# Pass 1 by terms, and the tail strip's transfers and operands in other shapes

**Trace summary.** How to read it: one execution, slowest core, us unless ns; L and a number is a source line. 1 busy time by engine, 2 the same in 40 slices (tenths; PEclk the granted TensorE clock), 3 DMA queues, 4 the chain that set the end, 5 groups by cost and what they waited for, 6 DMA issues and landing times.

```text
span 183.2 us, 2130 instructions
## 1 busy us (share of the span) xinstructions
PE 170.2 (93%) x780; PEld 139.6 (76%) x780; DVE 101.6 (55%) x206; ACT 50.8 (28%) x70; POOL 20.0 (11%) x40
## 2 busy tenths in 40 slices
PE   6999996999997999999999999999999999999920
PEld 6967875888885888777778888888888888888910
DVE  0588889996598239274154636527446365253330
ACT  2134433332433239173161221113112211100000
POOL 2102224431131000000000101001011010010110
PEclk9999999999999999999999999999999999999995
DMA  5999999999943800004011022220311120100100
GB/s 174 343 418 417 414 405 407 356 206 271 376 117 74 281 1 2 0 0 91 0 33 35 0 68 107 57 93 26 112 61 57 67 80 0 57 34 26 57 3 30
DMA packets 8826, 24.53 MB, mean 134 GB/s; under 512 B 1090, under 2 KB 1346, under 8 KB 8816
## 3 DMA queue, kind: packets, MB, share of 16 engines
q1 hardware_dynamic: 8816, 24.40, 39.5%
HBM read 20.21 MB, written 2.77 MB: 125 GB/s over the span
## 4 chain that ended last, share of the span: by engine, by line
PE 60%; DMA 16%; issue 8%; DVE 6%; SPq 2%; ACT 2%; POOL 1%; POOLq 0%; DVEq 0%
PE bank L558 18%; PE bank L554 18%; PE bank L555 18%; DMA AT<-in_adjt 16%; PE bank L564 3%; PE bank L563 3%; ACT w_hi L349 1%; DVE ring_early L407 1%; DVE S L407 1%; POOL power L290 1%; DVE w_lo L456 1%; SPq L211 1%; SPq L210 1%; DVE deg L424 1%; DVE dinv L442 0%
## 5 line engine op out<-in xcount | busy, mean ns | idle before, releaser
L558 PE MATMUL bank<-v_hi,w_lo 128*128 128x512 f32 (+1 forms) x134 | 52.1, 389 | 2.9 <-DVE w_lo L456 2.9
L554 PE MATMUL bank<-v_hi,w_hi 128*128 128x512 f32 (+1 forms) x134 | 52.0, 388 | 0.4 <-DVE v_lo L434 0.3
L555 PE MATMUL bank<-v_lo,w_hi 128*128 128x512 f32 (+1 forms) x134 | 51.9, 387 | 0.0
L554 PE MATMUL bank<-u_hi,w_hi 128*128 128x512 f32 (+1 forms) x96 | 35.9, 374 | 0.0
L558 PE MATMUL bank<-u_hi,w_lo 128*128 128x512 f32 (+1 forms) x96 | 35.8, 372 | 0.0
L555 PE MATMUL bank<-u_lo,w_hi 128*128 128x512 f32 (+1 forms) x96 | 35.6, 371 | 0.0
L558 PEld LDWEIGHTS bank<-v_hi,w_lo 128*128 128x128 f32 (+1 forms) x134 | 24.5, 183 | 9.8 <-DVE w_lo L456 4.0
L366 ACT ACTIVATE w_hi<-AT 128x640 fp32r<-128x640 f32 (+1 forms) x22 | 15.7, 718 | 51.6 <-PE bank L564 28.4
L554 PEld LDWEIGHTS bank<-v_hi,w_hi 128*128 128x128 f32 (+1 forms) x134 | 24.5, 183 | 6.4 <-issue 1.0
L555 PEld LDWEIGHTS bank<-v_lo,w_hi 128*128 128x128 f32 (+1 forms) x134 | 24.5, 183 | 5.6
L483 DVE TENSOR_TENSOR xs<-bank,xs 128x512 f32<-128x512 f32 (+1 forms) x12 | 7.8, 647 | 28.1 <-PE bank L564 28.1
(11 more groups left out here) (44 smaller groups left out, 137.1 us busy)
## 6 DMA issues: line engine op xcount, KB each, us to landing
AT<-in_adjt SPq DMA_DIRECT2D x9, 677.0 KB, 16.3
xs<-in_x SPq DMA_DIRECT2D x20, 256.0 KB, 4.4
ring_early<-in_adj SPq DMA_DIRECT2D x7, 677.0 KB, 16.0
out<-xs SPq DMA_DIRECT2D x10, 256.0 KB, 2.0
ring_own<-in_adj SPq DMA_DIRECT2D x2, 677.0 KB, 13.7
ring_own<-in_adj SPq DMA_DIRECT2D x2, 256.0 KB, 3.3
AT<-in_adjt SPq DMA_DIRECT2D x2, 256.0 KB, 3.5
t_hi<-t_hi SPq DMA_DIRECT2D x2, 253.9 KB
```

The costliest lines, as they stand in the source:

```text
L554: nc.tensor.matmul(dst, hi, v_high, start=first, stop=False)
L555: nc.tensor.matmul(dst, hi, v_low, start=False, stop=False)
L558: return nc.tensor.matmul(dst, lo, v_high, start=False, stop=last)
```

**Old kernel.**

| | us |
|---|---|
| median of three runs (183.46 to 185.28) | 184.26 |
| the profiled execution's own time | 185.0 |
| its span | 183.2 |
| busy: PE, DVE, ACT | 170.2, 101.6, 50.8 |
| first matmul of pass 1 starts | 9.65 |
| first matmul of strip 8 in pass 1 starts, before it waits for w_lo | 56.19 |
| w_hi of strip 8 starts (ACT) | 53.54 |
| last matmul starts | 174.76 |
| the last store is issued | 177.61 |

**Computes.**

```python
A = (adj + adj.T) * 0.5
A = A + eye(1354)
deg = sum(A, axis=1)
dinv = where(deg > 0, deg ** -0.5, 0)
A = dinv[:, None] * A * dinv[None, :]
y = (adj @ A) @ x
out = layernorm(x + y, eps=1e-5)      # over the 512 columns
```

**Change tried.**

- Pass 1 runs a strip by terms: eight matmuls hi x v_hi, then eight hi x v_lo, then eight lo x v_hi (strips 0 to 2 run the first two terms for each piece of w_hi). The last strip keeps the order by banks.
- The pieces of w_hi and of w_lo are counted apart: w_lo is cut in two for strip 0 alone, and w_low(d - 1) stands between degree(d) and inverse(d) from d = 2 on.
- Loads, residual loads and the store of the 74 tail rows of x and out go as 64 and 10 rows. The last ten rows of out are stored by ScalarE's queue.
- The last partitions of the tail operands are zeroed by VectorE at the start, and their matmuls run over 128 rows. t_hi and t_lo are 1376 wide instead of 1354; v_x is allocated earlier.
- The transpose's part of strip 0 is loaded by ScalarE's queue.

```diff
...
     HW2 = 768
+    TW = 1376
+    SPLIT = 64
     KH = FULL // 2
...
-    def pieces(k):
-        return ((0, 256), (256, SW)) if loaded(k) < EARLY else ((0, SW),)
-    def w_count(k, piece):
-        return sum(len(pieces(j)) for j in FULLS[:k]) + piece + 1
+    def hi_pieces(k):
+        return ((0, 256), (256, SW)) if k < 3 else ((0, SW),)
+    def lo_pieces(k):
+        return ((0, 256), (256, SW)) if k == 0 else ((0, SW),)
+    def count(pieces, k, c0):
+        return sum(len(pieces(j)) for j in FULLS[:k]) + [c[0] for c in pieces(k)].index(c0) + 1
+    def all_of(pieces, k):
+        return count(pieces, k, pieces(k)[-1][0])
...
                     sp.wait_ge(x_lo_done, d - NX + 1)
-                sp.dma_start(xs[:rows(k), e, :], x[k * P:k * P + rows(k), :]).then_inc(x_here[e], 16)
+                load_rows(xs[:, e, :], x, k, x_here[e])
...
                 if k < FULL:
-                    sp.dma_start(dst[:, :], src[k * P:(k + 1) * P, :]).then_inc(done, 16)
+                    sp.dma_start(dst[0:P, :], src[k * P:(k + 1) * P, :]).then_inc(done, 16)
                 else:
-                    sp.dma_start(dst[0:64, :], src[k * P:k * P + 64, :]).then_inc(done, 16)
-                    sp.dma_start(dst[64:TAIL, :], src[k * P + 64:N, :]).then_inc(done, 16)
+                    sp.dma_start(dst[0:SPLIT, :], src[k * P:k * P + SPLIT, :]).then_inc(done, 16)
+                    sp.dma_start(dst[SPLIT:TAIL, :], src[k * P + SPLIT:N, :]).then_inc(done, 16)
...
                 sp.dma_start(ring_strip(0, P, c0, c1), adj[0:P, c0:c1]).then_inc(ca_here[c], 16)
-                sp.dma_start(AT[:, 0, c0:c1], adjt[0:P, c0:c1]).then_inc(ct_here[c], 16)
             load_x(0)
...
                 sp.wait_ge(ln_done, i + 1)
+                p = min(p, SPLIT) if i == T else p
                 sp.dma_start(out[i * P:i * P + p, :], xs[:p, e, :]).then_inc(out_done[e], 16)
...
                 sp.wait_ge(out_done[e], 16 * x_uses(e))
+            sp.wait_ge(out_end, 16)
...
         def _(act):
+            for c, (c0, c1) in enumerate(chunks(0)):
+                act.dma_start(AT[:, 0, c0:c1], adjt[0:P, c0:c1]).then_inc(ct_here[c], 16)
             def x_high(d):
...
                 p = rows(k)
-                act.wait_ge(x_here[e], 16 * (d // NX + 1))
+                act.wait_ge(x_here[e], x_landed(d))
                 nc.scalar.activation(v_hi[:p, k, :], xs[:p, e, :], ACT.Copy, scale=0.5).then_inc(x_hi_done, 1)
...
                 if k == T:
-                    nc.scalar.activation(t_hi[:TAIL, :], ring_strip(d, TAIL, 0, N), ACT.Copy,
+                    nc.scalar.activation(t_hi[:TAIL, :N], ring_strip(d, TAIL, 0, N), ACT.Copy,
                                          scale=dinv[:TAIL, k:k + 1]).then_inc(t_hi_done, 1)
...
                 wait_slot1(act, k)
-                for c0, c1 in pieces(k):
+                for c0, c1 in hi_pieces(k):
                     nc.scalar.activation(slot1(w_hi, k, c0, c1), ring_strip(d, P, c0, c1), ACT.Copy,
...
                     at_high(i, h)
+            act.wait_ge(ln_done, NT)
+            act.dma_start(out[T * P + SPLIT:N, :], xs[SPLIT:TAIL, T % NX, :]).then_inc(out_end, 16)
...
         def _(dve):
+            for tile in (t_hi, t_lo, v_hi[:, T, :], v_x):
+                nc.vector.memset(words(tile[96:P, :]), 0.0).then_inc(zeroed, 1)
             def form_s(d):
...
                     dve.wait_ge(t_hi_done, 1)
-                    nc.vector.scalar_tensor_tensor(t_lo[:TAIL, :], ring_strip(d, TAIL, 0, N), dinv[:TAIL, k:k + 1],
-                                                   words(t_hi[:TAIL, :]), ALU.mult,
+                    nc.vector.scalar_tensor_tensor(t_lo[:TAIL, :N], ring_strip(d, TAIL, 0, N), dinv[:TAIL, k:k + 1],
+                                                   words(t_hi[:TAIL, :N]), ALU.mult,
                                                    ALU.subtract).then_inc(t_lo_done, 1)
...
                 wait_slot1(dve, k)
-                for n, (c0, c1) in enumerate(pieces(k)):
-                    dve.wait_ge(w_hi_done, w_count(k, n))
+                for c0, c1 in lo_pieces(k):
+                    dve.wait_ge(w_hi_done, count(hi_pieces, k, c0) if k == 0 else all_of(hi_pieces, k))
                     nc.vector.scalar_tensor_tensor(slot1(w_lo, k, c0, c1), ring_strip(d, P, c0, c1),
...
                 degree(d)
-                if d > EARLY:
+                if d >= 2:
                     w_low(d - 1)
...
                 x_low(d)
-                if d < EARLY:
-                    w_low(d)
+                if d == 0:
+                    w_low(0)
             w_low(NT - 1)
...
-            def product(dst, hi, lo, v_high, v_low, first, last, w_low=0):
+            def product(dst, hi, lo, v_high, v_low, first, last):
                 nc.tensor.matmul(dst, hi, v_high, start=first, stop=False)
                 nc.tensor.matmul(dst, hi, v_low, start=False, stop=False)
-                if w_low:
-                    pe.wait_ge(w_lo_done, w_low)
                 return nc.tensor.matmul(dst, lo, v_high, start=False, stop=last)
...
-                p1, p2 = TAIL + DUP1, TAIL + DUP2
-                nc.tensor.matmul(dst, t_hi[:p1, col:col + m], v_hi[:p1, s, c0:c1], start=first, stop=False)
-                return nc.tensor.matmul(dst, t_lo[:p2, col:col + m], v_x[:p2, c0:c1], start=False, stop=last)
+                nc.tensor.matmul(dst, t_hi[:, col:col + m], v_hi[:, s, c0:c1], start=first, stop=False)
+                return nc.tensor.matmul(dst, t_lo[:, col:col + m], v_x[:, c0:c1], start=False, stop=last)
...
                 if k == T:
+                    pe.wait_ge(zeroed, 4)
                     pe.wait_ge(x_packed, 64)
...
                     continue
+                if last:
+                    pe.wait_ge(x_lo_done, loaded(k) + 1)
+                    pe.wait_ge(w_hi_done, all_of(hi_pieces, k))
+                    pe.wait_ge(w_lo_done, all_of(lo_pieces, k))
+                    for m in range(G1):
+                        product(bank[m][:, :], slot1(w_hi, k, m * P, m * P + P), slot1(w_lo, k, m * P, m * P + P),
+                                v_hi[:, k, :], v_lo[:, k, :], first, last).then_inc(p1_acc, 1)
+                    continue
                 pe.wait_ge(x_hi_done, loaded(k) + 1)
-                pe.wait_ge(x_lo_done, loaded(k) + 1)
-                for m in range(G1):
-                    w_low = 0
-                    for j, (c0, c1) in enumerate(pieces(k)):
-                        if c0 == m * P:
-                            w_low = w_count(k, j)
-                            pe.wait_ge(w_hi_done, w_low)
-                    ins = product(bank[m][:, :], slot1(w_hi, k, m * P, m * P + P),
-                                  slot1(w_lo, k, m * P, m * P + P), v_hi[:, k, :], v_lo[:, k, :],
-                                  first, last, w_low)
-                    if last:
-                        ins.then_inc(p1_acc, 1)
-                if not last:
-                    ins.then_inc(p1_done, 1)
+                for c0, c1 in hi_pieces(k):
+                    pe.wait_ge(w_hi_done, count(hi_pieces, k, c0))
+                    for m in range(c0 // P, c1 // P):
+                        nc.tensor.matmul(bank[m][:, :], slot1(w_hi, k, m * P, m * P + P), v_hi[:, k, :],
+                                         start=first, stop=False)
+                    if c0 == 0:
+                        pe.wait_ge(x_lo_done, loaded(k) + 1)
+                    for m in range(c0 // P, c1 // P):
+                        nc.tensor.matmul(bank[m][:, :], slot1(w_hi, k, m * P, m * P + P), v_lo[:, k, :],
+                                         start=False, stop=False)
+                for c0, c1 in lo_pieces(k):
+                    pe.wait_ge(w_lo_done, count(lo_pieces, k, c0))
+                    for m in range(c0 // P, c1 // P):
+                        ins = nc.tensor.matmul(bank[m][:, :], slot1(w_lo, k, m * P, m * P + P), v_hi[:, k, :],
+                                               start=False, stop=False)
+                ins.then_inc(p1_done, 1)
...
```

More of the change, by code:

```diff
@@ L56, in u_slot @@
         return (0, 1, T)[m - G1]
-    EARLY = 3
     def chunks(d):
@@ L86, in gcn_residual_layernorm_kernel @@
         v_lo = sb("v_lo", [P, NT, D], f32r)
+        v_x = sb("v_x", [P, D], f32r)
+        t_hi = sb("t_hi", [P, TW], f32r)
+        t_lo = sb("t_lo", [P, TW], f32r)
         with nc.sbuf_tensor("ring_early", [P, NRING - NOWN, N], fp32) as ring_early:
@@ L92, in gcn_residual_layernorm_kernel @@
         u_lo = sb("u_lo", [P, G1, D], f32r)
-        v_x = sb("v_x", [P, D], f32r)
         xs = sb("xs", [P, NX, D])
@@ L97, in gcn_residual_layernorm_kernel @@
         S2 = sb("S2", [P, FULL, RW])
-        t_hi = sb("t_hi", [P, N], f32r)
-        t_lo = sb("t_lo", [P, N], f32r)
         ident2 = sb("ident2", [P, P])
@@ L120, in gcn_residual_layernorm_kernel @@
         fills = sem("fills")
+        zeroed = sem("zeroed")
         consts = sem("consts")
@@ L157, in gcn_residual_layernorm_kernel @@
```

(26 more changed lines are left out.)

**Effect.** Change in run time: -3.8%.

The changed kernel takes 177.57 us (median of four runs, 177.26 to 177.60); the kernel before takes 184.77 us beside it (median of four, 183.46 to 185.54). The ratio is 0.9615, 95% interval 0.9572 to 0.9657. The profiled execution took 177.6 us with a span of 175.8 us, so the two profiled spans differ by 7.4 us. A run more than 1.5% above the fastest of its kernel is left out of the medians.

What follows compares the result with a forecast made beforehand. TensorE was taken to bound the kernel, waiting for operands only in pass 1. The terms 2.9 + 0.3 - 0.5 + 0.3 + 2.5 + 0.2 = 5.7 us off 184.3 us gave 178.6 us, range 177.2 to 180.8 us.

Steps and rivals of the forecast that it cites:

- The waits for w_lo: Pass 1: by terms w_lo is wanted after sixteen matmuls instead of two, so all 2.9 us of its two waits go.
- The wait of 0.3 us for the first v_lo: Pass 1, TensorE's wait for the first v_lo: expected to go, gaining 0.3 us.
- A charge of 0.5 us for new waits for w_hi and w_lo of strips 1 and 2: Pass 1: short new waits at these strips were expected to take 0.5 us off the gain.
- Two queues for strip 0: Loads of strip 0: two queues may bring the first matmul forward by 0.3 us.
- The zero fills: Start of the kernel: claimed to run on an idle VectorE, with no time booked in the sum.
- The 74-row load of x: Loads: transfers ran at 171 and 231 GB/s around it; split as 64 + 10 rows they should stay near 400.
- no new wait at strip 8: Pass 1: TensorE reaches strip 8 about 2 us earlier, but the last strips land microseconds earlier, so no new stall forms.
- The last store: End of the kernel: the 74-row output store, 4.2 us of packets, was expected 2.5 us shorter when split.
- Tail operands of 128 rows: Tail strip's matmuls: operands of 128 rows were expected to give perhaps 0.2 us.

**Why the prediction was right, and where it was off.**

It forecast 178.6 us and faster; the time is 177.57 us. The main causes of the gain are two, and they make 6.8 of the 7.4 us by which the profiled spans differ. TensorE's waits in pass 1 are gone: 216 matmuls that took 53.2 us take 49.0 us, which with a start 0.2 us later gives 3.9 us. The 74-row store at the end is shorter: from the last matmul to the end of the span are 5.55 us instead of 8.44 us, 2.9 us. The last 0.6 us lie in the passes behind. The forecast gain was 5.7 us and the measured one is 7.2 us. The two main mechanisms were right; terms that brought nothing and terms that were too small offset each other in part, so that the total is nearer than its parts.

- The waits for w_lo, forecast to go whole (2.9 us): right in mechanism and undersized. In the trace of before TensorE stood idle 1.80 us at strip 3, but the matmul ahead of it had started at 26.89 us and the next at 29.08 us, 2.19 us apart where 0.23 us is the pace. That wait costs 1.96 us, the one at strip 8 1.24 us (56.19 to 57.66 us), each with another 0.1 us in the slow first matmul behind it (the next start comes 0.33 and 0.34 us later instead of 0.23 us): 3.4 us. With pass 1 put back alone the kernel took 179.38 us, with the wait at strip 3 and none at strip 8.
- The wait of 0.3 us for the first v_lo, forecast to go and to move the first matmul forward: this step failed. By terms the first matmul does not need v_lo, but it needs w_hi. In the kernel before v_lo was ready at 9.55 us and w_hi's first piece at 9.50 us, so at most 0.05 us was to be had. TensorE's wait now names w_hi, and the first matmul starts 2.33 us behind the addition of the strip's last piece, where it was 2.34 us.
- A charge of 0.5 us for new waits for w_hi and w_lo of strips 1 and 2: not needed. In the kernel before, strips 0 to 2 lost 0.7 us, of it 0.3 us ahead of strip 1 (15.15 to 15.67 us), which the waits view did not name; 0.1 us is left. The charge would have been due without the other changes: with pass 1 alone changed, TensorE waits 0.83 us for w_hi of strip 1, and 1.5 us in all are lost.
- Two queues for strip 0 would bring the first matmul forward by 0.3 us, an estimate with no row behind it: this step failed. It came at 9.87 us instead of 9.65 us, and that is scatter: 9.64 to 9.90 us in five profiled kernels with two queues, 9.36 to 9.86 us in three with one. The second piece of strip 0 was added 0.5 us sooner (5.89 us instead of 6.40 us), but the last piece, which sets the first matmul, was added at 7.54 us instead of 7.31 us, and at 7.31 to 7.57 us against 7.04 to 7.52 us over all of them. VectorE waited 0.70 us for the transpose's part of it. SyncE, rid of three issues, had sent the next strips' loads sooner (the first of adj at 2.70 us instead of 4.00 us), and I take it that these ran beside that transfer; no run isolates it. What the changed loads gave is strip 1: w_hi of strip 1 starts at 14.11 to 14.37 us with them and at 14.87 to 15.26 us without. Over the first 8 us the transfers moved 279 GB/s instead of 239 GB/s. I put it down to the two queues, as no other part of the change alters a load this early, but no run undoes them alone. SyncE's issues for strip 0 ended at 2.06 us instead of 3.48 us. From 30 to 35 us the kernels move 401 GB/s before and 407 GB/s after.
- The zero fills run on an idle VectorE: nearly so. They kept it until 4.81 us, and the first piece of strip 0, landed at 4.48 us, was added at 4.92 us; the last piece was waited for all the same, so they cost nothing.
- The 74-row load of x slows the transfers from 36 us on and the split keeps them near 400 GB/s: this step failed. The stretch from 36 to 39 us is at 174 GB/s after and was at 171 GB/s before. The last strips did land sooner, the transpose of strip 8 at 46.84 us instead of 49.63 us, but with x's tail rows in one transfer again it still landed at 47.77 us, and the kernel took 177.65 us, no change. The conclusion drawn from it, no new wait at strip 8, held for another reason, which is luck: there was more room than thought. With pass 1 alone changed and the old loads, TensorE came to strip 8 at 54.36 us with w_hi ready at 54.16 us; with the new loads and the old pass 1, w_lo was ready in time. Either covers strip 8.
- The last store, forecast 2.5 us shorter: right, 2.9 us. With the store alone changed in the kernel before, the span ended 5.62 us behind the start of the last matmul, so this gain stands by itself. It is the number of rows. Cut as 37 + 37 rows on the same two queues, the kernel took 183.55 us, 6.0 us more, with 76 packets in 7.5 us against 4.2 us for 74 rows in one and 1.4 us for 64 + 10. The traces show the engines: over the store the DMA share is 0.11 of 16 engines for 74 rows and 0.06 for 37 + 37, that is 1.8 and 1.0 engines, and it is 0.89, 14 engines, at the height of the store as 64 + 10. The packets under 512 B, which are no rows, number 2 for 74 rows, 2 for 37 + 37 and 26 for 64 + 10, where SyncE's queue has 80 packets for 64 rows and ScalarE's 20 for ten. Shared evenly, 38 packets on each of two engines in 4.2 us are 0.11 us a packet, and 76 on one in 7.5 us are 0.10 us, and the highest rate fell from 53 to 27 GB/s. So the two halves of 37 rows shared one engine. Why the row count sets the number of engines is not shown.
- Tail operands of 128 rows, forecast at 0.2 us, an estimate with no row behind it: the passes behind the tail strip's first matmul gained 0.6 us. With the matmuls over 122 and 100 rows again, and the fills kept, the kernel took 177.90 us, so the rows give 0.33 us. The other 0.27 us stay open.

The waits were also sized against the wrong total. Behind its first matmul pass 1 lost 4.2 us by the matmuls' starts, and the waits that the view names there sum to 2.9 us.

**What to carry to other kernels.**

Take a wait's price from the starts of the two instructions around it, less the usual step; TensorE's idle time at strip 3 was smaller, 1.80 us against 1.96 us. Before you book a wait as a gain, look when the next operand that the instruction needs is ready. When a strip's operands are made one behind the other, run the terms in the order in which they come, so that the last has the time of the others. Look at the row count of each transfer whose end someone waits for, and split off a part that many engines share, not an even half: as 64 + 10 rows the last store ran on up to 14 engines and took 1.4 us, as 37 + 37 it ran on one and took 7.5 us. Two changes that cover the same wait don't add up: here pass 1 alone saves 2.7 us and the rest alone 2.2 us of a loss of 4.2 us, 4.1 us together. Look at the clock in each trace before you compare two of them.

**What the runs showed of the hardware.**

- A store of 148 KB took 4.2 us of packets as 74 rows, 7.5 us as 37 + 37 rows and 1.4 us as 64 + 10 rows, and both of the last two used two queues. The DMA share was 0.11 of 16 engines with 74 rows, 0.06 with 37 + 37 and up to 0.89 with 64 + 10: 1.8, 1.0 and 14 engines.
- With the store alone changed in the kernel before, TensorE stood idle 1.81 us at strip 3, and 1.3 us behind the start of the next matmul its granted clock fell from 1.00 to 0.50 of full speed for 3.4 us. Matmuls started 0.43 us apart instead of 0.23 us, and strip 3 lost 1.6 us more than in the profile of before. The kernel before had the same wait, 1.80 us, in its profile and no such fall.
- In the kernel after the loads run at 174 GB/s and then 267 GB/s from 36 to 42 us, with the engines' share at 1.01 to 1.02 and 407 GB/s shortly before; with x's tail rows in one transfer they run at 213 and 234 GB/s there. The tail strip's transfers, 64 rows each but for the last ten, end by 43.8 us. No run isolates the cause of the slow stretch; it stays open.
- 122 and 100 rows instead of 128 in the two tail matmuls of a row block made the passes behind 0.33 us longer, 111.67 us instead of 111.34 us, though the operands are smaller.
